# Gathering raw rows and transforming them inside the expert loop, with biases as one-hot products

## The diff under test

The table and the scores in HBM are gone. For each token tile GpSimd gathers two raw rows of `x` per token (the two ends of its edge), TensorE transposes both and multiplies them with the centred weights into one bank, and ScalarE copies that bank to `gx`; the token's own row is transposed and multiplied with the gate part only. The norm of the gathered rows is computed by VectorE (`stats`) and applied to the scores and to the head weights in `group`. The first 14 token tiles go through this ahead of the loop; the other 35 do inside it, one in an iteration, at the iterations in `FRONT`. Expert weights are loaded straight into the low half's place and split there. The expert biases, as a high and a low row per expert, are added by a product with a one-hot column (`oh`), GELU reads the bank, and ScalarE instead of VectorE copies the second product out. The banks of the first product, the turned hidden rows and the second product are one deep until iteration `ALONE`, and two deep from there. There are four levels of full tiles instead of five, and the last token group of seven is split in four and three.

```diff
-SIZES = (4, 3, 7, 7, 7, 7, 7, 7)
-FULL = (1, 2, 3, 4, 5)
+SIZES = (4, 3, 7, 7, 7, 7, 7, 4, 3)
+FULL = (1, 2, 3, 4)
...
-PLAN = {2: (1, FAST), 3: (7, WIDE), 4: (16, WIDE), 5: (25, WIDE), 6: (34, WIDE), 7: (43, WIDE)}
+PLAN = {2: (-1, THIRD), 3: (6, SEVEN), 4: (13, SEVEN), 5: (20, SEVEN), 6: (27, SEVEN), 7: (34, FOUR), 8: (40, THREE)}
+AHEAD = {3: -7, 4: -7, 5: -7, 6: -7, 7: -5, 8: -7}
...
+    FRONT = {k: PLAN[GROUP[k]][0] + AHEAD[GROUP[k]] + k - START[GROUP[k]] for k in range(PRO, NT)}
+    AT = {j: k for k, j in FRONT.items()}
...
+        def front_banks(k):
+            return (bank[0], bank[1], bank[3]) if k < PRO and k % 2 == 0 else (bank[5], bank[6], bank[7])
...
+        ALONE = max(AT) + 3
+        def h_bank(j):
+            return bank[5] if j >= ALONE and j % 2 else bank[1]
...
+        def bank_back(j):
+            return 2 if j > ALONE else 1
...
+                    for i in range(2):
+                        pool.indirect_dma_start(gathered(k)[:, i, :], None, x,
+                                                bass.IndirectOffsetOnAxis(edge[:, at, i * GT + t:i * GT + t + 1], 0)
+                                                ).then_inc(f_rows[home(k)], 16)
...
             for j in range(-1, TILES + 3):
...
                 if j + 1 < TILES:
                     x_high(j + 1)
+                if 0 <= j < TILES:
+                    gelu(j)
+                if kp is not None:
+                    own_turned_out(kp)
+                    rows_out(kp)
+                run(rest, parts[0])
                 if j >= 3:
                     store_tile(j - 3)
-                if 0 <= j < TILES:
-                    gelu(j)
...
+                if k is not None:
+                    turned_out(k)
+                if 2 <= j < TILES + 2:
+                    y_out(j - 2)
+                if kp is not None:
+                    own_out(kp)
                 if 1 <= j <= TILES:
                     h_high(j - 1)
+                run(rest, parts[1])
...
+            def stats(k):
+                dve.wait_ge(f_rows[home(k)], 32 * uses(k))
+                dve.bn_stats(st[:, k % SLOTS, 0, :], gathered(k)[:, 0, :])
+                dve.bn_stats(st[:, k % SLOTS, 1, :], gathered(k)[:, 1, :]).then_inc(f_stat, 1)
...
-            def add_bias1(j):
...
-                dve.tensor_tensor(hb[:, j % 2, :], bank[1 + j % 2][:, :], b1bc[:, ds(e, HID)], ALU.add
-                                  ).then_inc(p_bias, 1)
...
-            def add_bias2(j, e):
...
-                dve.tensor_tensor(yb[:, j % YR, :], bank[5 + j % 2][:, 0:D], b2bc[:, ds(e >> 1, D)], ALU.add
-                                  ).then_inc(p_yout, 1)
...
+            def turn_rows(k):
+                pe.wait_ge(f_rows[home(k)], 32 * uses(k))
+                if k >= front_back(k):
+                    pe.wait_ge(f_turned, k - front_back(k) + 1)
+                transpose_pair(front_banks(k)[0], gathered(k)[:, 0, :])
+                transpose_pair(front_banks(k)[0][:, D:2 * D], gathered(k)[:, 1, :]).then_inc(f_turn, 1)
...
+            def row_product(k):
+                pe.wait_ge(f_turned, k + 1)
...
+                for i, (a, b) in enumerate(((0, TW), (TW, GW))):
+                    for c in range(KC):
+                        at = i * D + c * P
+                        ins = pe.matmul(front_banks(k)[2][:, a:b], turned[:, k % 2, at:at + P], wcat[:, c, a:b],
+                                        start=c == 0, stop=c == KC - 1)
+                ins.then_inc(f_prod, 1)
...
             def first_product(j, at):
...
+                if j >= bank_back(j):
+                    pe.wait_ge(p_gelu, j - bank_back(j) + 1)
...
+                pe.matmul(o, oh[:, j:j + 1].to_broadcast([ROWS, P]), br[:, 0:HID], start=False, stop=False)
...
             def second_product(j, at):
...
+                pe.matmul(o, oh[:, j:j + 1].to_broadcast([ROWS, P]), br[:, HID:HID + D], start=False, stop=False)
...
+            for k in range(1, PRO):
+                turn_rows(k)
+                turn_own(k)
+                front_products(k - 1)
...
             for j in range(-1, TILES + 2):
...
                 if j >= 2:
                     second_product(j - 2, places.pop(j - 2))
+                if kp is not None:
+                    own_row_product(kp)
+                if k is not None:
+                    turn_rows(k)
...
                 if 1 <= j <= TILES:
                     turn_h(j - 1)
                 if j + 1 < TILES:
                     first_product(j + 1, places[j + 1])
...
+                if k is not None:
+                    row_product(k)
+                    turn_own(k)
```

More of the change, by code:

```diff
@@ L24 @@
 RING = 4
+EARLY = 6
+PRO = 14
 XR = 3
@@ L79, in gnn_moe @@
     START = [sum(SIZES[:g]) for g in range(GROUPS + 1)]
-    BASE = [START[g] if g < BEFORE else GT * (g % 2 == 0) for g in range(GROUPS)]
     GROUP = [g for g in range(GROUPS) for _ in range(SIZES[g])]
-    SLOT = [BASE[g] + k - START[g] for k, g in enumerate(GROUP)]
-    assert START[GROUPS] == NT and START[BEFORE] <= GT and max(SIZES) <= GT
+    SLOTS = 2 * GT
+    SLOT = [k % SLOTS for k in range(NT)]
+    BASE = [START[g] % SLOTS for g in range(GROUPS)]
+    OWN = [START[g] % GT for g in range(GROUPS)]
+    assert START[GROUPS] == NT and all(OWN[g] + SIZES[g] <= GT for g in range(GROUPS))
+    assert START[BEFORE] == GT and START[BEFORE + 1] == PRO == SLOTS
     TILES, DUMMIES = pieces(n, E)
@@ L108, in complete, with home, before, uses @@
         return min(TILES, 2 * START[max(FROM, GROUP[k]) + 1] + E - 1)
+    FRONT = {k: PLAN[GROUP[k]][0] + AHEAD[GROUP[k]] + k - START[GROUP[k]] for k in range(PRO, NT)}
+    AT = {j: k for k, j in FRONT.items()}
+    assert len(AT) == NT - PRO and min(AT) == -1
+    def home(k):
+        return k if k < RING + EARLY else (k - RING - EARLY) % RING
+    def before(k):
+        return -1 if k < RING + EARLY else home(k) if k < 2 * RING + EARLY else k - RING
+    def uses(k):
+        return 1 if before(k) < 0 else 1 + uses(before(k))
     xs = nc.dram_tensor("dispatched_rows", [XS_ROWS, D], F32).ap()
@@ L138, in gnn_moe @@
         edge = sb("edge", [P, SEVENS, 2 * GT], I32)
[L139 to L143, removed]
+        own = sb("own", [P, NT, E + 1])
+        st = sb("st", [P, SLOTS, 2, 6])
+        ln = [sb(f"ln_{i}", [P, 2 * GT]) for i in range(9)]
+        rst = sb("rst", [P, GT, 2])
+        sc2 = sb("sc2", [P, GT, 2, H])
         sc = sb("sc", [P, GT, H])
@@ L183, in gnn_moe @@
         ti = sb("ti", [P, 3, LEVELS], I32)
+        eqt = sb("eqt", [P, ROWS])
+        oh = sb("oh", [ROWS, P], F32R)
+        br = sb("bias_rows", [ROWS, HID + D], F32R)
+        wcat = sb("wcat", [P, KC, AW + 1])
+        gx = sb("gx", [P, SLOTS, GW])
+        xr = sb("xr", [P, GT, D])
+        rows = sb("rows", [P, RING, 2, D])
+        xo = sb("xo", [P, RING, D])
+        turned = sb("turned", [P, 2, 2 * D])
+        turned_own = sb("turned_own", [P, 2, D])
+        squares = sb("squares", [P, D])
         with ExitStack() as early:
@@ L211, in gnn_moe @@
         xTlo = sb("xTlo", [P, KC * P], F32R)
+        yb = sb("yb", [P, YR, D])
         xin = sb("xin", [P, XR, D])
[L213 to L217, removed]
+        s_w = [sem(f"s_w{e}") for e in range(E)]
+        s_whi, s_wlo, s_brows, s_bhi, s_blo = (sem(k) for k in ("s_whi", "s_wlo", "s_brows", "s_bhi", "s_blo"))
         s_const, s_wcat, s_attn, s_gw, s_gb, s_edge, s_gwr = (
@@ L222, in gnn_moe @@
                              "s_centred"))
[L223 to L227, removed]
+        f_rows = [sem(f"f_rows{i}") for i in range(RING + EARLY)]
+        f_own = [sem(f"f_own{i}") for i in range(RING)]
+        f_turn, f_turned, f_prod, f_out, f_stat = (
+            sem(k) for k in ("f_turn", "f_turned", "f_prod", "f_out", "f_stat"))
+        f_own_turn, f_own_turned, f_own_prod, f_own_out = (
+            sem(k) for k in ("f_own_turn", "f_own_turned", "f_own_prod", "f_own_out"))
+        s_steps = sem("s_steps")
         s_xin, s_x2st = ([sem(f"{k}{i}") for i in range(2)] for k in ("s_xin", "s_x2st"))
@@ L246, in use, with gathered, front_back, hT_bank @@
         def use(k):
-            return SLOT[:k + 1].count(SLOT[k])
+            return k // SLOTS + 1
+        def gathered(k):
+            return rows[:, home(k), :, :] if home(k) < RING else rows0[:, home(k) - RING, :, :]
+        def front_banks(k):
+            return (bank[0], bank[1], bank[3]) if k < PRO and k % 2 == 0 else (bank[5], bank[6], bank[7])
+        def front_back(k):
+            return 2 if k < PRO else 1
+        rank_bank = bank[2][:, 0:GT * E]
+        count_bank = bank[2][:, GT * E:GT * E + E]
+        oh_bank = bank[2][0:ROWS, P:2 * P]
+        own_product = slice(D, D + E + 1)
+        assert GT * E + E <= P
+        ALONE = max(AT) + 3
+        def h_bank(j):
+            return bank[5] if j >= ALONE and j % 2 else bank[1]
+        def hT_bank(j):
+            return bank[7] if j >= ALONE and j % 2 else bank[3]
+        def y_bank(j):
```

(285 more changed lines are left out.)

341 lines of the change are left out of this document (142 added, 199 removed).

## The computation

```python
xn = layernorm(x)
xt = (xn @ weight).reshape(n, 4, 64)
alpha = softmax(leaky_relu(einsum('ehd,hd->eh', xt[row], attn_l) + einsum('ehd,hd->eh', xt[col], attn_r)), axis=1)
msg = einsum('nh,nhd->nd', alpha[:n], xt[col[:n]])       # only the first n edges count
x = x + tile(msg, 4)
xf = layernorm(x)
probs = softmax(xf @ gate_w + gate_b); cw = the two largest, others 0
out = x + sum_e cw[:, e] * (gelu(xf @ W1[e] + b1[e]) @ W2[e] + b2[e])   # W1 256x512, W2 512x256
```

## Baseline

| | before |
|---|---|
| median of 3 runs (lowest to highest) | 699.06 us (697.58 to 701.76) |
| profiled execution / its span | 699.63 us / 697.9 us |
| TensorE busy | 488.9 us (70%) |
| VectorE busy | 432.9 us (62%) |
| ScalarE busy | 292.4 us (42%) |
| GpSimd busy | 300.4 us (43%) |
| moved by DMA | 115.25 MB, mean 165 GB/s |

### One profiled run, no edit

One profiled execution on the slowest core, in us unless ns is written; L12 is line 12 of the kernel. 1 busy time (PEld: TensorE's weight loads), 2 busy tenths in 40 slices (PEclk: granted clock), 3 DMA queues, 4 the chain that ended last, 5 costly groups with the idle time before them and its releaser, 6 DMA issues.

```text
span 697.9 us, 13012 instructions
## 1 busy us (share of the span) xinstructions
PE 488.9 (70%) x2936; PEld 410.7 (59%) x2936; DVE 432.9 (62%) x1356; ACT 292.4 (42%) x651; POOL 300.4 (43%) x328
## 2 busy tenths in 40 slices
PE   6988700027505877697778988798999999999500
PEld 4766500016404767576667876697899987777400
DVE  4576417717522867488677886855566677777742
ACT  1677704205502564454655546543344434333100
POOL 1000047477067106727747470520000277766673
PEclk9999955558856999799999999999999999999855
DMA  4589696432323343634635443333222478877783
GB/s 139 198 291 313 196 363 231 136 111 81 125 78 116 107 131 122 209 97 143 226 125 175 153 151 114 121 105 129 70 77 77 142 219 256 247 236 232 213 252 99
DMA packets 84887, 115.25 MB, mean 165 GB/s; under 512 B 14516, under 2 KB 72780, under 8 KB 84560
## 3 DMA queue, kind: packets, MB, share of 16 engines
q1 hardware_dynamic: 56368, 67.51, 30.3%
q0 software_dynamic: 13328, 33.15, 15.6%
q10 hardware_dynamic: 15120, 13.77, 5.9%
HBM read 65.52 MB, written 48.95 MB: 164 GB/s over the span
## 4 chain that ended last, share of the span: by engine, by line
PE 38%; DVE 17%; issue 15%; ACT 8%; DMA 7%; POOL 6%; DVEq 3%; SPq 2%; ACTq 2%; POOLq 0%
PE bank L1062 6%; PE bank L1146 5%; PE bank L1150 4%; PE bank L1128 4%; PE bank L1147 4%; PE bank L1124 4%; PE bank L1125 4%; PE bank L1135 4%; DVE hb L961 3%; POOL dispatched_rows L479 3%; PE bank L1029 3%; DVEq L960 3%; ACT hThi L606 3%; DVE xr L988 2%; ACT bank L562 2%
## 5 line engine op out<-in xcount | busy, mean ns | idle before, releaser
L479 POOL DMA_INDIRECT dispatched_rows<-gx,posi x98 | 100.9, 1029 | 140.8 <-DVE posi L917 89.0
L494 POOL DMA_INDIRECT gx<-expert_rows,posi x98 | 98.7, 1007 | 130.0 <-DMA expert_rows<-yb 99.0
L1146 PE MATMUL bank<-w2hi,hThi 128*128 x420 | 120.9, 318 | 31.7 <-ACT hThi L606 28.6
L600 ACT ACTIVATE hb<-hb 128x512 f32<-128x512 f32 x105 | 66.3, 631 | 128.2 <-DVE hb L961 118.1
L980 DVE TENSOR_TENSOR hTlo<-bank,hThi 128x512 fp32r<-128x512 f32 x105 | 72.3, 688 | 71.8 <-ACT hThi L606 71.7
L1147 PE MATMUL bank<-w2lo,hThi 128*128 x420 | 112.2, 292 | 0.0
L1146 PEld LDWEIGHTS bank<-w2hi,hThi 128*128 128x128 f32 x420 | 82.3, 196 | 44.0 <-issue 42.7
L961 DVE TENSOR_TENSOR hb<-bank,b1bc 128x512 f32<-128x512 f32 x105 | 72.3, 688 | 47.5 <-PE bank L1128 28.9
L1124 PE MATMUL bank<-w1hi,xThi 128*128 x210 | 97.3, 463 | 1.1 <-ACT xThi L596 1.1
L596 ACT ACTIVATE xThi<-bank 128x256 fp32r<-128x256 f32 x105 | 40.2, 383 | 134.3 <-PE bank L1029 134.3
L1125 PE MATMUL bank<-w1lo,xThi 128*128 x210 | 86.8, 413 | 0.0
(11 more groups left out here) (167 smaller groups left out, 773.7 us busy)
## 6 DMA issues: line engine op xcount, KB each, us to landing
xin<-dispatched_rows SPq DMA_DIRECT2D x105, 128.0 KB
expert_rows<-yb ACTq DMA_DIRECT2D x105, 128.0 KB
w_stage<-w SPq DMA_DIRECT2D x16, 512.0 KB, 7.2
transformed_rows<-xt SPq DMA_DIRECT2D x7, 1036.0 KB, 5.6
xa<-x SPq DMA_DIRECT2D x7, 896.0 KB, 6.3
xr<-gnn_rows SPq DMA_DIRECT2D x49, 128.0 KB, 3.6
out<-xr SPq DMA_DIRECT2D x49, 128.0 KB, 3.2
xr<-x SPq DMA_DIRECT2D x6, 896.0 KB, 7.3
```

What stands on the lines that cost most here:

```text
L479: pool.indirect_dma_start(xs, bass.IndirectOffsetOnAxis(posi[:, k, i:i + 1], 0), gx[:, SLOT[k], 0:D], None, bounds_check=XS_ROWS - 1, oob_ ...
L494: pool.indirect_dma_start(gx[:, c + i * GT, 0:D].bitcast(I32), None, ys, bass.IndirectOffsetOnAxis(posi[:, k, i:i + 1], 0), bounds_check=X ...
L1146: pe.matmul(o, lhs, weights(w2hi, at, c * D, D), start=c == 0, stop=False)
```

## On the chip

Run time went up by 18.6%.

The changed kernel takes 829.38 us (median of 4 runs, 826.38 to 834.27) against 700.18 us before: ratio 1.186, 95% interval 1.179 to 1.193. That is 129 us slower, where 50 us faster was forecast. The profiled execution took 826.38 us with a span of 824.6 us.

The account below looks back on a forecast made before the run. Table-bound start, then a TensorE-held loop: 105 us to the first tile, 262 us for 38 iterations with front work, 261 us for 67 alone, about 10 us waiting, 12 us behind the loop; 650 us, range 618 to 690 us.

Parts of the forecast that it names:

- until the first tile of sorted rows is transposed: Start, ahead of the loop: table removed, 14 token tiles prepared; first tile at 105 us, 45 us earlier than before.
- the next 38 tiles, with front work: Loop iterations that also transform the other 35 token tiles: 38 at an estimated 6.9 us, 262 us.
- the rest, to the end of the last product: Later loop: 67 tiles alone at 3.9 us (261 us), plus about 10 us waiting for the last group's scatter.
- after the last product: Behind the loop: combining starts 14 tiles earlier, so only the last three token tiles are left, 12 us.
- the two products that add the biases: In each loop tile: one-hot bias products cost about 0.35 us, while VectorE's 0.69 us bias add leaves the chain.
- 3.9 us for a tile alone: Loop without front work: 67 tiles at 3.9 us each, 261 us; 3.4 us a tile was read before the change.
- an iteration with front work at 6.9 us: In the loop: each of 38 iterations with token tiles transformed inside takes an estimated 6.9 us.
- The 4.9 us a tile: Loop before the change, while later token groups are prepared: about 4.9 us a tile, against 3.4 us alone.
- The third step that failed: Start: 28 gathers at about 1 us, eight weight splits and two token groups remain; first tile at 105 us.
- The strongest way to the other side: Front work in loop: one-deep banks could lockstep TensorE, ScalarE, VectorE at 8.5 us an iteration, 711 us; slower overall: chance 0.09.
- the front work costs TensorE: In the loop, per transformed token tile: 1.04 us products, two extra transposed blocks and small products, an estimated 2.2 us.
- 10 us had been put down for waiting: In the loop: about 10 us waiting for the last token group's scatter.

Follow-up runs that it names:

- the last run: Changed kernel with 128 bias rows, gathers three tiles further ahead, and the 16 expert weight loads moved from ScalarE's to SyncE's queue: 670.63 us, ratio 0.959.

## Afterwards

### Why the prediction was wrong

The kernel became slower for two reasons of about the same size, and a third, smaller one took from the gain. The forecast was a sum, and its terms can be set beside the traces: of the changed kernel, and of the same kernel with the three causes below undone (us; the spans of the profiled executions are their sums).

| | forecast | changed kernel | causes undone |
|---|---|---|---|
| until the first tile of sorted rows is transposed | 105 | 127.1 | 112.9 |
| the next 38 tiles, with front work (gathered rows transformed in the loop) | 262 | 347.1 | 256.0 |
| the rest, to the end of the last product | 271 | 329.8 | 282.0 |
| after the last product | 12 | 20.6 | 20.9 |
| sum | 650 | 824.6 | 671.7 |

The first cause is a price that was taken too low: 0.35 us a tile for the two products that add the biases. They took 1.13 us, 105 times, on a TensorE that is busy all the time where the loop runs alone. They run on 64 rows between products on 128, so that neither their weight load nor the next one is hidden. With these products on 128 rows, and nothing else of the loop altered, the kernel took 763.3 instead of 829.4 us, and a tile alone 3.81 instead of 4.60 us. The forecast of 3.9 us for a tile alone was near for 128 rows; the shape was in the changed kernel (`ROWS = 64`) and was not held against the 128 rows of the loop's products whose step had been measured.

The second cause was not in the sum at all: GpSimd issued its transfers in the order of its program, and gathers that TensorE needs in each iteration with front work stood behind the 14 scatters of a token group. The prediction counted GpSimd's operations at the start and at the end, but not the order of the two kinds inside the loop. Five iterations waited for gathered rows, 59.2 us in total, and took 70 us more than undisturbed ones, with the granted clock at 0.50 in the longest wait. Issuing the gathers three tiles earlier, alone, brought 760.0 us, 69 us less than the changed kernel. With the 128 bias rows as well it took 688.4 us, 141 us less.

The forecast put an iteration with front work at 6.9 us, and undisturbed ones took 7.05 us. That they agree is luck: 0.77 us of it came from the 64 bias rows, and with 128 rows they took 6.28 us. The 4.9 us a tile that the forecast read for the loop with token groups before the change was somewhat high as well: the row named for it, 261 products in 50 us at 24 to a tile, gives 4.6 us.

The third step that failed is the first tile at 105 us. In the changed kernel it was transposed at 127.1 us (151.2 before), since ScalarE spent its first 30 us mostly on issuing 16 weight loads, single issues taking up to 5.64 us, while its first copy, and TensorE behind it for 25.7 us, waited. The prediction named the splits of the weights at the start, but not the time that issuing their loads takes from ScalarE. With the loads moved to SyncE's queue, on top of the two repairs above, the first tile came at 112.9 instead of 129.0 us, and the kernel took 670.6 us.

The strongest way to the other side was named wrongly. It was to be the one-deep banks, with the engines in lockstep at 8.5 us an iteration. But undisturbed iterations with front work became shorter, from 7.05 to 6.28 us, when only the bias products on TensorE became cheaper, and with the earlier gathers TensorE was busy for 23.93 and 25.00 us of two stretches of 25; so the banks did not set their time. The prediction had a slow time (711 us) for a reason that the runs do not bear out.

What was right: TensorE's waits for sorted rows went from 52.9 to 13.7 us; the front work costs TensorE 7.05 - 4.60 = 2.45 us a tile (forecast 2.2 us); after the last product 20.6 us were left instead of 39.5 us, though not the forecast 12 us. The idea of the change is sound: with 128 bias rows, earlier gathers and the loads on another queue, none of which alters what it does, it is 4.1% faster than the kernel before (ratio 0.959, interval 0.956 to 0.961), near 20 us above the forecast. By the table these are 8 us at the first tile, 11 us in the rest of the loop and 9 us after the last product, less 6 us in the iterations with front work. In the rest of the loop the first twelve tiles took 65 us, 19 us more than at 3.81 us a tile, where 10 us had been put down for waiting; the cause stays open.

### What to carry to other kernels

Where a product with few rows stands between full ones on a busy TensorE, price it by the starts of the products around it, or fill its rows with zeros: the padding saved 0.79 us a tile here, and the padded products cost no more than their neighbours of the same width. When a change moves transfers onto a queue that already has others, write out the order in that queue and ask which of them the bounding engine waits for next; and count an engine's DMA issues as its time when they stand ahead of its first work. When a term of the forecast comes out right, see whether two errors in it have cancelled.

### What the runs showed of the hardware

- Two products on 64 rows among products on 128 rows cost 1.13 us a tile (0.75 us between the start of the product before the first and that of the one after it, instead of 0.23 us without it), and 0.33 us on 128 rows, although their listed mean durations differ by only 0.10 us each.
- The issue of a 512 KB load from ScalarE's queue took 0.45 us for the first and up to 5.64 us when several stood ahead of it; ScalarE's first copy came only behind the last of the 16, at 31.67 us.
- TensorE's granted clock was 0.50, the lower of its two levels (1.2 GHz), in the last 7 us of a wait of 19.1 us and in the 2 us of full work behind it, so that a wait cost more than its own length: 59.2 us of waits taken away brought 69 us. The Trainium skill, "TensorE: Matmul & The Clock Gate", Part 1, describes a clock gate with these two levels; the clock of 0.50 from 50 to 100 us in the start of the last run and of 1.00 in the loop alone agree with it.
